# Layer borders of a two-part graph network: dense states asked a body ahead, edge path and state stores first in the last two steps, VectorE's loops at the head of a fetch block

## The chip, the cores and the metric

The kernel runs on one core of one Trainium2 chip. Its time is the device time of one execution in microseconds, the median of the runs shown. A core has five engines that run their own instruction streams and meet only at semaphores: TensorE (PE in the profile), VectorE (DVE), ScalarE (ACT), GpSimd (POOL) and SyncE (SP). In this kernel SyncE does nothing but issue DMAs, and GpSimd nearly nothing but indirect DMAs, eight or sixteen a step.

## What is computed

x holds 100,000 nodes of 64 features; 25,000 edges (src, dst) are sorted by dst, with 32 edge features each. Two residual parts follow one another.

```python
edge_index = jnp.stack([src, dst])
h = jnp.maximum(_layernorm(x, axis=-1), 0.0)
x = x + _L0_gnn_ref(h, edge_index, ...)      # gather, segment sum, two-layer perceptron
h = jnp.maximum(_layernorm(x, axis=-1), 0.0)
x = x + _L1_gnn_ref(h, edge_index, edge_attr_32, ...)
# _L1_gnn_ref, five layers:
for l in range(W1.shape[0]):
    h = _leaky(x @ W1[l] + b1[l]) @ W2[l] + b2[l]
    e = _leaky(edge_attr @ We1[l] + be1[l]) @ We2[l] + be2[l]
    msg = h[src] * e * dot_scale[l]
    agg = jax.ops.segment_sum(msg, dst, num_segments=n)
    out = x + agg * res_w[l]
    mu = jnp.mean(out, axis=-1, keepdims=True)
    var = jnp.mean(jnp.square(out - mu), axis=-1, keepdims=True)
    x = (out - mu) * jax.lax.rsqrt(var + LN_EPS) * ln_g[l] + ln_b[l]
```

The change touches the five layers (and the placement of all of VectorE's loops).

## The kernel before

The five layers (function `layers`) keep states for the edges' ends only, not for all nodes. The 25,000 edges are 25 bodies of 1024, numbered 0 to 24. For each edge a layer needs the state of its target ("dst"), which the previous layer wrote in this body's own rows, and of its source ("src"), which may stand in any body's rows. So a body first loads its rows of the state table `st_d` densely into `ST` (512 KB, `load_state` on SyncE), and GpSimd then overwrites the source half with eight indirect lookups (`look`, L1575). Layer 0 has no states yet: GpSimd gathers both ends from the node table, sixteen gathers a body (L1562). The last layer writes no states but scatters its rows into the output, eight indirect DMAs a body (L1586). Since a lookup may hit any body, no lookup of a layer may start before the last state store of the layer before.

Of a body, TensorE turns the source half (L1612) and the target half (L1623), applies the perceptron (L1631, L1638, L1640), VectorE multiplies by the edge factor (`msg`, L1887), makes running sums (`scan`, L1893) and adds, TensorE turns back (L1647, L1661), VectorE takes statistics (L1913, L1918) and a shift (L1871), and ScalarE applies the normalisation, source half (`apply_src`, L1787) and then target half (`apply_dst`, L1779), into `NS`, which SyncE stores (L1528 in layer 0, L1534 after it). That is the edge path. It waits on the layer's weights `wcur`, which VectorE copies at each layer's start (L2005, L2003).

Beside it, in layers 0 to 3, runs the node path, which computes rows of the output for nodes that no edge reaches: SyncE loads 1000 nodes (`load_nodes`, `XN`, L1518), VectorE takes statistics (L1946) and centres (L1954), TensorE turns the nodes (`n_in`, L1670) and makes products (L1684), ScalarE squares (L1808), VectorE reduces (L1964), then five rounds go between VectorE (`n_v`, L1974 to L1984) and ScalarE (`n_s`, L1816 to L1825), TensorE turns the result (`n_coef`, L1700), ScalarE copies it (`n_coef_set`, L1831), TensorE makes the output (`n_final`, L1704, L1706), VectorE scales and adds (`n_out`, `n_add`, L1991, L1996) and SyncE stores it (`store_nodes`, L1538).

The order on each engine is written by hand as a list of (ahead, step): in slot c the step runs for body c + ahead. `staged` turns such a list into a prologue, a hardware loop of four slots a turn and an epilogue. `all_layers` calls it for layer 0, for layers 1 to 3 in an outer hardware loop, and for layer 4. All engines and DMA queues work strictly in order, and every wait holds up what stands behind it. In the last slots of a layer only steps with little ahead are left, in the same order as in the loop; then the next layer's prologue begins.

SyncE seeds some semaphores with `CREDIT` by increments (L1494), and the output semaphores of three tables by eight real stores, each awaited (L1497 to L1504).

## Time and profile before

| | |
|---|---|
| median of 3 runs | 3708.52 us (3704.2 to 3714.52) |
| profiled execution | 3720.06 us, its span 3718.3 us |
| mean granted clock of TensorE | 0.822 |
| busy: PE, DVE, ACT, POOL | 66%, 66%, 54%, 55% |
| stage before the layers | to about 1202 us |
| layer 0 | 1202 to 1815 us |
| layers 1, 2, 3 | to 2257, 2699, 3139 us |
| layer 4 | to the end |

In a timeline row stand the start, the duration, the engine, the line of the kernel, what is written and read, the count, and in brackets how long the engine was idle before and what released it. "issue" as a releaser means that the profile shows nothing the engine waited for. SPq and POOLq are the instructions of the queues themselves. In a row of one line's instructions stand minimum, median and maximum in ns.

### The profile page before, as it was taken

To read this page: it belongs to the slowest core of one execution; us is meant where nothing else is said; L and a number is where in the kernel's file an instruction comes from. 1 tells how busy PE (TensorE), PEld (TensorE's weight loads), DVE (VectorE), ACT (ScalarE), POOL (GpSimd) and SP (SyncE) were. 2 spreads that over 40 slices of the span, in tenths; PEclk is the share of its full clock that TensorE was granted. 3 is DMA by queue.
4 is the path that set the end of the run, shared out by engine and by line. 5 is a ranking of instruction groups with operands and counts; after the bars stand their busy time and mean duration, and the time that the engine had idled before them with its cause. 6 is when DMAs were issued, how large, how long until landed. Compare 5 with 4: busy or idle time off the path is not lost.

```text
span 3718.3 us, 56392 instructions
## 1 busy us (share of the span) xinstructions
PE 2457.9 (66%) x11786; PEld 1312.0 (35%) x11786; DVE 2471.9 (66%) x9881; ACT 2004.3 (54%) x5224; POOL 2062.5 (55%) x2017
## 2 busy tenths in 40 slices
PE   3776777666998366667587775787757775444433
PEld 2433344332443133333244442444434443111111
DVE  3656666665777378878599995989869996322322
ACT  0222222224666388888477884877758785222222
POOL 3477777750000777776255543555355552777776
PEclk9988888878999578888799997999879997555555
DMA  7644454436775233333333332333233332111210
GB/s 285 194 122 116 120 138 120 118 82 200 253 255 197 82 115 117 128 120 113 105 103 121 115 101 89 111 113 121 84 99 121 121 112 98 60 57 59 64 54 22
DMA packets 285728, 446.50 MB, mean 120 GB/s; under 512 B 111955, under 2 KB 122551, under 8 KB 283444
## 3 DMA queue, kind: packets, MB, share of 16 engines
q1 hardware_dynamic: 191480, 374.78, 30.4%
q0 software_dynamic: 80000, 36.56, 6.4%
q10 hardware_dynamic: 14096, 33.75, 2.4%
q14 instruction: 133, 1.09, 0.1%
q8 instruction: 19, 0.31, 0.0%
HBM read 267.98 MB, written 202.86 MB: 127 GB/s over the span
## 4 chain that ended last, share of the span: by engine, by line
DVE 21%; PE 15%; ACT 13%; issue 10%; POOL 4%; DMA 3%; DVEq 0%; POOLq 0%; ACTq 0%; SPq 0%
DVE ly_WT L1964 6%; ACT ly_NS L1787 4%; ACT ly_NS L1779 3%; PE banks L1631 3%; DVE ly_t_st L1918 3%; POOL ly_X L1562 2%; POOL ly_ST L1575 2%; DVE ly_tn_st L1946 2%; PE banks L1706 2%; DMA ly_ST<-st_d,ly_gi 2%; PE bank L1661 2%; DVE ly_WT L1982 2%; ACT ly_ST L1766 1%; PE banks L1638 1%; PE banks L1612 1%
## 5 line engine op out<-in xcount | busy, mean ns | idle before, releaser
L1575 POOL DMA_INDIRECT ly_ST<-st_d,ly_gi x800 | 864.5, 1081 | 586.4 <-issue 306.4
L1562 POOL DMA_INDIRECT ly_X<-x_d,ly_gi x400 | 413.6, 1034 | 127.7 <-issue 127.4
L858 POOL DMA_INDIRECT agg_d<-fs_sums,fs_addi x200 | 330.8, 1654 | 148.6 <-issue 70.1
L1964 DVE TENSOR_REDUCE ly_WT<-ly_SQ 125x10 f32<-125x640 f32 x400 | 325.0, 812 | 119.7 <-ACT ly_SQ L1808 118.6
L1631 PE MATMUL banks<-ly_XT,wcur 64*128 64x512 f32 x500 | 184.0, 821 | 223.1 <-ACT ly_XDT L1744 223.1
L1684 PE MATMUL banks<-rhs,ly_TT 64*125 64x320 f32 x1600 | 329.9, 516 | 0.0
L1612 PE MATMUL banks<-ident,ly_ST 128*128 128x128 f32 x500 | 104.1, 346 | 296.7 <-DMA ly_ST<-st_d,ly_gi 272.5
L1918 DVE BATCH_NORM_STATS2 ly_t_st<-bank 128x6 f32<-128x64 f32 x1000 | 143.1, 215 | 223.2 <-PE bank L1661 223.1
L1808 ACT ACTIVATE ly_SQ<-banks 125x640 f32<-125x640 f32 x400 | 276.8, 693 | 22.9 <-PE banks L1684 19.8
L864 POOL DMA_INDIRECT flags<-in_x_dram,fs_gi x200 | 214.4, 1072 | 69.2 <-issue 50.2
L1779 ACT ACTIVATE ly_NS<-bank,ly_t_nb,ly_t_rs 128x64 f32<-128x64 f32 x800 | 248.7, 443 | 0.0
L1787 ACT ACTIVATE ly_NS<-bank,ly_t_nb,ly_t_rs 128x64 f32<-128x64 f32 x800 | 245.9, 406 | 0.0
L1586 POOL DMA_INDIRECT out_dram<-ly_XD,ly_li x200 | 198.3, 991 | 72.4 <-issue 65.0
L1887 DVE SCALAR_TENSOR_TENSOR ly_MSG<-banks,wcur,ly_E 128x512 f32<-128x512 f32 x125 | 93.8, 750 | 182.6 <-PE banks L1640 182.5
L1555 POOL COPY ly_gi<-srci 128x8 int32 (+1 forms) x25 | 6.0, 241 | 361.0 <-SPq L1494 360.9
L1183 PE MATMUL bank<-eat,wall 64*128 64x512 f32 x150 | 106.9, 799 | 147.1 <-ACT fs_E L911 147.1
L1638 PE MATMUL banks<-ly_XT,wcur 128*128 128x512 f32 x250 | 173.7, 783 | 41.0 <-ACT ly_HB L1749 33.8
L1684 PEld LDWEIGHTS banks<-rhs,ly_TT 64*125 64x125 f32 x1600 | 157.3, 211 | 123.0 <-issue 104.5
L1739 ACT ACTIVATE ly_XT<-banks,wcur 128x512 f32<-128x512 f32 x25 | 19.5, 778 | 330.3 <-PE banks L1612 307.5
L1612 PEld LDWEIGHTS banks<-ident,ly_ST 128*128 128x128 f32 x500 | 78.4, 181 | 337.3 <-DMA ly_ST<-st_d,ly_gi 310.9
L1749 ACT ACTIVATE ly_HB<-banks,wcur 128x1024 f32<-128x1024 f32 x125 | 139.3, 1114 | 86.8 <-PE banks L1631 86.8
L1704 PE MATMUL banks<-wrow,ly_SST 48*125 48x512 f32 x200 | 122.8, 696 | 83.4 <-ACT ly_SST L1831 83.4
(348 smaller groups left out, 6487.0 us busy)
## 6 DMA issues: line engine op xcount, KB each, us to landing
ly_ST<-st_d SPq DMA_DIRECT2D x100, 512.0 KB, 5.7
st_d<-ly_NS SPq DMA_DIRECT2D x77, 512.0 KB, 6.2
e_d<-fs_E SPq DMA_DIRECT2D x125, 256.0 KB
ly_E<-e_d SPq DMA_DIRECT2D x125, 256.0 KB, 8.1
st_d<-ly_NS SPq DMA_DIRECT2D x25, 1024.0 KB, 7.3
out_dram<-ly_ON SPq DMA_DIRECT2D x102, 250.0 KB
agg_d<-flags ACTq DMA_DIRECT2D x16, 1566.5 KB, 30.3
ly_XN<-x_d SPq DMA_DIRECT2D x100, 250.0 KB
```

Source lines behind the costliest of these rows:

```text
L858: pool.indirect_dma_start(out=agg_d, out_offset=bass.IndirectOffsetOnAxis(ap=addi[:, b.u, k:k + 1], axis=0), in_=sums[:, b.u, k, :], in_of ...
L864: pool.indirect_dma_start(out=G[:, b.w, k, :], out_offset=None, in_=x, in_offset=bass.IndirectOffsetOnAxis(ap=gi[:, b.w, k:k + 1], axis=0) ...
L1562: pool.indirect_dma_start(out=X1[:, b.w, k, :], out_offset=None, in_=x1_d, in_offset=bass.IndirectOffsetOnAxis(ap=gi[:, b.w, k:k + 1], axi ...
L1575: pool.indirect_dma_start(out=ST[:, b.w, k, :], out_offset=None, in_=st_rows, in_offset=bass.IndirectOffsetOnAxis(ap=gi[:, b.w, k:k + 1], ...
L1612: last = nc.tensor.transpose(IN[:, k * P:(k + 1) * P], ST[:, b.w, 2 * k:2 * k + 2, :].rearrange("p a f -> p (a f)"), ident[:])
L1631: last = nc.tensor.matmul(PS2[:, a * GRP:(a + 1) * GRP], wcur[a * F:(a + 1) * F, W1_C:W1_C + HID], XT[a * F:(a + 1) * F, b.u, :], start=Tr ...
L1684: last = nc.tensor.matmul(NODES[q % 2][0:CP, a * GRP:a * GRP + LEAD], TT[a * F:(a + 1) * F, b.w, q * CP:(q + 1) * CP], rhs[a * F:(a + 1) * ...
L1779: last = nc.scalar.activation(NS[:, b.u, ET + g, :], BACK_DST[:, g * F:(g + 1) * F], ACT.Identity, bias=t1["nb"][:, g:g + 1], scale=t1["rs ...
L1787: last = nc.scalar.activation(NS[:, b.u, g, :], BACK_SRC[:, g * F:(g + 1) * F], ACT.Identity, bias=t1["nb"][:, ET + g:ET + g + 1], scale=t ...
L1808: nc.scalar.activation(SQ[:, q % 2], NODES[q % 2][0:CP, :].rearrange("p (a c) -> p a c", a=2)[:, :, 0:LEAD], ACT.Square).then_inc(sn[f"sq{ ...
L1918: last = nc.vector.bn_stats(t1["st"][:, g, :], BACK_DST[:, g * F:(g + 1) * F])
L1964: nc.vector.tensor_reduce(WT[:, b.u, 2 * q:2 * q + 2, :, 0], SQ[:, q % 2].rearrange("p a (l f) -> p a l f", f=F), AX.X, ALU.add).then_inc( ...
```

## The change

- SyncE seeds `xd_out`, `st_out` and `on_out` by increments of 16; the eight stores go.
- The dense states of bodies 0 to 3 of the next layer are loaded in the last two slots of a layer (`load_ahead`), before its last two state stores; `load_state` then skips these bodies, and the first lookup of a layer waits for the state stores itself (`look`). GpSimd no longer waits for each layer's weights, and its wait for all output stores moves from the start of layer 4 to that layer's first `last_idx`, ahead of body 2's lookups.
- `tail`: in layers 0 to 3 the last two slots become one list of its own on all engines but GpSimd, with the edge path of bodies 23 and 24 first, then the node path.
```diff
-def staged(eng, count, *stages, layer=0, turn=4):
+def fetched(eng, lo, hi, long=False):
...
+    if eng.engine != mybir.EngineType.DVE:
+        return eng.Fori(lo, hi)
+    if long:
+        return eng.bass.Fori(lo, hi, engines=bass.OrderedEngineSet([eng.engine]), hint_back_edge=True)
+    return eng.bass.Fori(lo, hi, engines=bass.OrderedEngineSet([eng.engine]), head_slot={eng.engine: 0})
+
+def staged(eng, count, *stages, layer=0, turn=4, tail=None):
...
-    with eng.Fori(0, turns) as j:
+    with fetched(eng, 0, turns) as j:
         for c in range(turn):
             beside(c, j, 0, count)
-    for c in range(count - turn * turns):
-        beside(c, turns, 0, count - turn * turns)
+    left = count - turn * turns
+    for c in range(left - 2 if tail else left):
+        beside(c, turns, 0, left)
+    if tail:
+        stages = tail
+        beside(left - 2, turns, 0, left)
...
+            for k in (*xd_out, *st_out, *on_out):
+                sp.sem_inc(k, 16)
             sp.wait_ge(cleared, 1)
-            for w in range(4):
-                sp.dma_start(xd_d[w * P:(w + 1) * P, :], ...).then_inc(xd_out[w], 16)
-                sp.wait_ge(xd_out[w], 16)
...
+            def load_ahead(b):
+                if not final_body(b):
+                    return
+                stored = [b.value(("first four", u), b.layer * (16 * ((BODIES + 1 - u) // 2)) + 16 * 3) for u in (0, 1)]
+                rows = [b.value(("rows", w), ((b.layer % 2) * BODIES + w) * P) for w in range(4)]
+                turned = b.now
+                wait_apart(sp, sp_passed, (s["dst_turned"], turned))
+                for u in (0, 1):
+                    wait_apart(sp, sp_passed, (st_out[u], stored[u]))
+                for w in range(4):
+                    sp.dma_start(ST[:, w]..., st_d[bass.ds(rows[w], P), :]).then_inc(st_in[w], 16)
+
             def load_state(b):
+                if isinstance(b.i, int) and b.i < 4:
+                    return
...
-                       [(4, load_ea), (4, load_nodes), (4, load_state), (0, store_state), (0, store_nodes)],
+                       [(4, load_ea), (4, load_nodes), (4, load_state), (1, load_ahead), (0, store_state), (0, store_nodes)],
...
+                       tails=[[(1, load_ahead), (0, store), (1, store), (0, store_nodes), (1, store_nodes)] for store in (store_first, store_state)])
...
+                stored = [(st_out[u], b.value(("layer stored", u), b.layer * (16 * ((BODIES + 1 - u) // 2)) + 16)) for u in (0, 1)]
+                wait_apart(pool, passed, (s["idx"], b.now), (st_in[b.w], b.in4(skip=1)),
+                           *(stored if isinstance(b.i, int) and b.i == 0 else ()))
...
             def last_idx(b):
+                if isinstance(b.i, int) and b.i == 0:
+                    for u in (0, 1):
+                        pool.wait_ge(on_out[u], 16 * (L - 1) * ((BODIES + 1 - u) // 2) + 16)
...
-                pool.wait_ge(weights, l + 1)
+                pool.wait_ge(weights, 1)
...
+            closing = [(1, down), (1, back_src), (1, join), (1, first_dst), (0, n_coef), (0, n_final), (1, n_cross), (1, n_coef), (1, n_final)]
```

The tails of ScalarE and VectorE are written in the same way; ScalarE's is shown by its rows. First, ScalarE in a middle layer's last slot but one, from the copy of body 23's coefficients on, before (`ly_NS` are the normalised states, `ly_SST` the coefficients, `ly_LV` and `ly_SS` the node path's rounds):

```order
L1831 COPY ly_SST<-banks01 48x125
L1785 ISA
L1787 ACTIVATE ly_NS<-bank3,ly_t1_nb,ly_t1_rs 128x64 x8
L1779 ACTIVATE ly_NS<-bank2,ly_t1_nb,ly_t1_rs 128x64 x8
L1816 ACTIVATE ly_LV<-ly_RV 125x8
L1822 ACTIVATE ly_SS<-ly_LV 125x8
L1816 ACTIVATE ly_LV<-ly_RV 125x8
L1822 ACTIVATE ly_SS<-ly_LV 125x8
L171 ACTIVATE ly_t1_ln<-ly_t1_var,epsc 128x16
L173 ACTIVATE ly_t1_rs<-ly_t1_ln 128x16
```

And from the last square (`ly_SQ`) of body 24 on, now:

```order
L1838 ACTIVATE ly_SQ<-banks01 125x640
L1815 ISA
L1817 ACTIVATE ly_NS<-bank3,ly_t1_nb,ly_t1_rs 128x64 x8
L1809 ACTIVATE ly_NS<-bank2,ly_t1_nb,ly_t1_rs 128x64 x8
L188 ACTIVATE ly_t1_ln<-ly_t1_var,epsc 128x16
L190 ACTIVATE ly_t1_rs<-ly_t1_ln 128x16
L1815 ISA
L1817 ACTIVATE ly_NS<-bank3,ly_t1_nb,ly_t1_rs 128x64 x8
L1809 ACTIVATE ly_NS<-bank2,ly_t1_nb,ly_t1_rs 128x64 x8
L1861 COPY ly_SST<-banks01 48x125
L1848 ACTIVATE ly_LV<-ly_RV,eps2c 125x8
L1852 ACTIVATE ly_SS<-ly_LV 125x8
```

Both bodies' states are now made before the first coefficients are copied, and all rounds of the node path of body 24 stand behind them.

Then SyncE from the last two state stores of a middle layer to the loads of the last layer, before (`st_d<-ly_NS` is the state store, `out_0_dram<-ly_ON` the output store of the nodes, `ly_E2<-e_d` the edge factors, `ly_ST<-st_d` the dense states):

```order
L1534 DMA st_d<-ly_NS 128x1024
L1538 ISA
L1538 DMA out_0_dram<-ly_ON 125x512
L1532 REGISTER_ALU
L1534 ISA
L1534 DMA st_d<-ly_NS 128x1024
L1538 DMA out_0_dram<-ly_ON 125x512
L1485 REGISTER_ALU
L1485 COMPARE_AND_BRANCH
L1508 DMA ly_E2<-e_d 128x512
L1514 DMA ly_ST<-st_d 128x1024
```

And now:

```order
L1532 DMA ly_ST<-st_d 128x1024
L1558 REGISTER_ALU
L1560 ISA
L1560 DMA st_d<-ly_NS 128x1024
L1560 ISA
L1560 DMA st_d<-ly_NS 128x1024
L1564 ISA
L1564 DMA out_0_dram<-ly_ON 125x512 x2
L1502 REGISTER_ALU
L1502 COMPARE_AND_BRANCH
L1519 DMA ly_E2<-e_d 128x512 x4
```

The fourth dense load stands first here, three more ahead of it. Both state stores now go ahead of both output stores, and the loads of the next layer (in the middle layers edge factors and nodes by turns) stand behind the last output store, as before.

## Rows read from the trace of the kernel before

**Rows 1.** Timeline, start of layer stage: start us, us, engine, line, operation, count, idle.

```profile
1214.11 1.09 POOL L1562 DMA_INDIRECT ly_X<-x_d,ly_gi  x1 [9.57 <-issue]
```

**Rows 2.** One line's instructions, L1562, 1300 to 1760: count, durations ns, first and last start.

```profile
L1562 POOL DMA_INDIRECT ly_X<-x_d,ly_gi x336: 1000/1004/1881, 1299.2 to 1753.4; - x168
...
DMA to landing us min/median/max: 2.3/3.0/6.0
```

**Rows 3.** Timeline, VectorE, loop of layer 0.

```profile
1365.35 2.12 DVE L1876 BATCH_NORM_STATS2 ly_t_st<-ly_X 128x6 f32<-128x64 f32 x16 [1.14 <-DMA ly_X<-x_d,ly_gi]
...
1386.67 0.17 DVE L1974 SCALAR_TENSOR_TENSOR ly_RV<-ly_NV,ly_WT 125x8 f32<-125x8 f32 x1 [2.43 <-issue]
...
1651.45 0.17 DVE L1974 SCALAR_TENSOR_TENSOR ly_RV<-ly_NV,ly_WT 125x8 f32<-125x8 f32 x1 [2.65 <-issue]
```

**Rows 4.** One line's instructions, L1876, 1755 to 1800.

```profile
L1876 DVE BATCH_NORM_STATS2 ly_t_st<-ly_X x16: 203/214/217, 1761.2 to 1763.1; 128x6 f32<-128x64 f32 x16
```

**Rows 5.** Chain of waits in order of time, border near 2257.

```profile
2256.82 3.76 DMA st_d<-ly_NS
```

**Rows 6.** Timeline, all engines, second layer border.

```profile
2236.10 0.69 ACT L1808 ACTIVATE ly_SQ<-banks 125x640 f32<-125x640 f32 x1
...
2243.61 0.63 PE L1661 MATMUL bank<-ident,ly_XDT 128*128 128x128 f32 x4 [1.52 <-ACT ly_NS L1779]
...
2248.39 0.17 DVE L1871 SCALAR_TENSOR_TENSOR ly_t_nb<-ly_t_tw,ly_t_rs 128x16 f32<-128x16 f32 x1 [0.75 <-ACT ly_t_rs L173]
...
2249.82 0.20 DVE L1979 TENSOR_TENSOR ly_SV<-ly_SS 125x40 f32<-125x40 f32 x1 [0.59 <-ACT ly_SS L1822]
...
2251.69 0.26 ACT L1831 COPY ly_SST<-banks 48x125 f32<-48x125 f32 x1 [0.47 <-PE banks L1700]
...
2254.17 2.47 ACT L1779 ACTIVATE ly_NS<-bank,ly_t_nb,ly_t_rs 128x64 f32<-128x64 f32 x8
...
2257.64 0.28 SPq L1538 DMA_DIRECT2D out_dram<-ly_ON  x1
...
2259.16 0.48 SPq L1518 DMA_DIRECT2D ly_XN<-x_d  x1
...
2261.26 0.60 DVE L2005 COPY wcur<-wall 128x838 f32 x1 [3.65 <-issue]
...
2268.88 1.11 DVE L1946 BATCH_NORM_STATS2 ly_tn_st<-ly_XN 125x6 f32<-125x64 f32 x8 [7.02 <-DMA ly_XN<-x_d]
...
2270.83 1.44 POOL L1575 DMA_INDIRECT ly_ST<-st_d,ly_gi  x1 [8.27 <-DMA ly_ST<-st_d]
...
2271.50 1.09 PE L1670 MATMUL banks<-ident,ly_CT 125*128 125x125 f32 x4 [15.43 <-DVE ly_CT L1954]
...
2283.13 1.12 PE L1612 MATMUL banks<-ident,ly_ST 128*128 128x128 f32 x4 [10.54 <-DMA ly_ST<-st_d,ly_gi]
```

**Rows 7.** Groups by line, GpSimd, 3200 to 3680: count, busy us, mean ns, idle.

```profile
L1586 POOL DMA_INDIRECT out_dram<-ly_XD,ly_li x176 | 174.5, 992 | 50.5 <-issue 50.5
```

**Rows 8.** One line's instructions, L139, 1200 to 1240: GpSimd's queue.

```profile
L139 POOLq EVENT_SEMAPHORE  x2: 43/4465/8887, 1204.3 to 1222.5; - x2
```

**Rows 9.** One line's instructions, L1494: SyncE's increments.

```profile
L1494 SPq EVENT_SEMAPHORE  x86: 17/17/17, 1202.2 to 1207.6; - x86
```

**Rows 10.** DMA issues: count, KB each, median us from issue to landing.

```profile
ly_ST<-st_d SPq DMA_DIRECT2D x100, 512.0 KB, 5.7
...
fm_X<-in_x_dram SPq DMA_DIRECT2D x97, 256.0 KB, 2.9
```

**Rows 11.** Timeline, VectorE, last layer border.

```profile
3139.70 0.59 DVE L2003 COPY wcur<-wall 128x838 f32<-128x838 f32 x1
```

**Rows 12.** Timeline, TensorE, last layer border.

```profile
3160.48 1.09 PE L1612 MATMUL banks<-ident,ly_ST 128*128 128x128 f32 x4 [22.24 <-issue]
```

**Rows 13.** Timeline, GpSimd, last layer border.

```profile
3149.07 1.03 POOL L1575 DMA_INDIRECT ly_ST<-st_d,ly_gi  x1 [2.33 <-DMA ly_ST<-st_d]
...
3189.32 1.03 POOL L1586 DMA_INDIRECT out_dram<-ly_XD,ly_li  x1 [8.02 <-issue]
```

38 lines of the change are left out of this document (17 added, 21 removed).

## The prediction

> **What bounds the kernel now.** I read four views in this order: the page with its 40 slices, the timeline of the layer stage by engine, the chain of waits at each layer border, and single lines where a wait had to be dated. The reader is to see four different limits.
>
> In layer 0 GpSimd issues 16 gathers a body and never rests. From its first gather at 1214.11 to its last at 1753.4 [rows 1, 2] it issues 400 in 539.3 us, 21.6 us a body. VectorE is right behind it: at body 6 it still waits for the rows (1.14 us, idle before 1365.35) [rows 3]. Then comes a hole of 2.43 us with no releaser at 1386.67, and three more like it, the last of 2.65 us at 1651.45, four in all, one each time its four-body loop goes round [rows 3]. After the first of them VectorE waits for no gather again. It reads the last body's rows at 1761.2 [rows 4], though the last gather, issued at 1753.4 with a median landing of 3.0, was there at about 1756.4 [rows 2]: it is 4.8 us late.
>
> At a layer border everything stops. Body 24's states are stored at 2256.82 and land 3.76 later [rows 5]. Only then does SyncE ask for the next layer's dense states, and the first lookup starts at 2270.83; TensorE turns body 0 at 2283.13 [rows 6]. The borders near 1815 and 2699 look the same. The last layer is GpSimd's again: 176 scatters at 992 ns with 0.29 idle before each [rows 7], lookups between them, no other gap between scatter 0 and the last two bodies.
>
> **The change, part by part.**
>
> *Start of the layer stage.* Eight seed stores, each awaited, become eight increments. GpSimd's first gather waited 8.9 us, from 1204.3 to 1213.2 [rows 8], for the first seed store, and issued 0.9 later, at 1214.11 [rows 1]. Now the wait ends with SyncE's increments. 86 of them took 1202.2 to 1207.6 [rows 9], 0.063 each, and the new ones stand behind them, so the wait ends at 1207.7 and the gather starts at 1208.7: 5.4 us earlier. Since GpSimd bounds layer 0, all of it is kept. Bounds: 5 (VectorE's clears still run beside the first gathers) and 5.5. I take 5.4.
>
> *VectorE's layer-0 loop at a block's head.* I count 343 instructions in it. The four holes of 2.43 to 2.65 follow its back edges. If they go, about 10 us of VectorE's time goes, but GpSimd's 21.6 a body lies beneath: only the lateness of 4.8 can come back, less the 1 us by which VectorE followed landings at first. I take 3.8, bounds 0 and 4.8. By the Trainium skill, "Runtime: NRT & Kernel Launch", section on instruction fetch mechanics, an engine such as this holds two blocks of 256 instructions and a taken branch to a block outside them must fetch it first; 343 from slot 0 need two blocks. By that rule the holes vanish and the term is the same 3.8; the routing loop, which I count at 553, would still fetch, so I book nothing there.
>
> *Tail of a layer: edge path first.* Take the second border. ScalarE is free at 2236.8 (the square at 2236.10 and its 0.69) [rows 6]. It now applies body 23 at once, in two runs like the 2.47 at 2254.17: to 2241.7. TensorE's turn back of body 24, at 2243.61 before [rows 6], follows at 2241.8. From it to the shift at 2248.39 were 4.8 us; node work on VectorE stood between (body 23's add, body 24's third variance term) and is moved behind. I estimate it at 1.3 of these 4.8, so the shift is done at 2245.4. Two more such runs [rows 6] end at 2250.3, against 2256.64. The state store goes out 6.4 us earlier.
>
> *Dense states asked ahead.* Four loads of 512 KB, issued behind body 22's stores, cost nothing there: no instruction of body 23 or 24 waits for them. The first lookup now waits for the last store alone: 2250.4 + 3.8 [rows 5] + 0.9 as at the start = 2255.1, where 2270.83 stood. Lookups would let TensorE start 12.3 later (2270.83 to 2283.13) [rows 6], at 2267.4: 15.7 earlier.
>
> *What is late instead.* The node path of bodies 23 and 24 is now behind the edge path on ScalarE and VectorE. The coefficient copy of body 23 starts at 2250.3; from that copy (2251.69) to the output store (2257.64) are 5.95 [rows 6], so body 23's row is done at 2256.2. Then come body 24's first term and cross terms, an estimated 0.9, three rounds between VectorE and ScalarE (one ran from the shift at 2248.39 to 2249.82, at most 1.4; the two before it have shorter terms, so I take 1.2) [rows 6], 3.7 in all, and 1.9 from the last round to its copy (2249.82 to 2251.69): the copy is at 2262.7, the output store at 2268.6, against 2257.64, 11.0 later. Queued behind that store's wait on SyncE is the load of the next layer's first nodes; it was issued 1.5 after the store (2259.16) and is now issued at 2270.1. Queued behind the same adds on VectorE are the weights' copy, which TensorE waits for (2261.26, after a hole of 3.65), and the node statistics (2268.88) [rows 6], and TensorE turns the nodes before it turns body 0's states. The node load took 9.7 in the crowd (2259.16 to 2268.88) [rows 6]; a load of its size without a crowd 2.9 [rows 10]. I take 5.5: the four state loads are out of its way but the other loads are not, and it is near the 5.7 of a state load in the loop [rows 10]. Then 2275.6, 2.6 to the nodes' transpose (2268.88 to 2271.50), 1.1 for it: body 0 is turned at 2279.3 instead of 2283.13, a gain of 3.8, not 15.7. Ends: with 9.7 it is -0.4; with 2.9 the weights' copy, 2268.5 + 3.65 + 0.6, is as late, and the gain is 6.4. Three borders: 3 x 3.8 = 11.4, from -1 to 19. The hint for the outer loop is worth nothing as long as the node load is later.
>
> *Last border.* No nodes follow, so only the weights' copy stands. It began at 3139.70, with no hole before it [rows 11], and moves by 11.0 to 3150.7; TensorE turns body 0 at 3151.4 instead of 3160.48 [rows 12]. Lookups are there (first at about 3136.6, was 3149.07) [rows 13]. From here the steps to the first scatter are as before, so it moves by 9.1, from 3189.32 [rows 13] to 3180.2, and GpSimd's hole before it grows from 8.02 to over 11. The wait for all output stores, now in front of the third lookup group, ends at about 3157, when GpSimd comes there at 3158. Bounds: 5 (the node path later by 4 than I work out) and 12 (lookups bound).
>
> Sum: 5.4 + 3.8 + 11.4 + 9.1 = 29.7. The profiled execution took 3720.06 (span 3718.3), so 3690.4 for one like it; it was 11.5 above the median of the runs shown, 3708.52, and no row says that the gain differs there. I predict 3679.
>
> **The rivals.**
>
> *A, the node loads stay slow.* They still need 9.7 [rows 6], for eight loads are issued close together. Against it: the crowd was twice as large in bytes. The three middle borders then come 0.4 later each: 3708.5 - 5.4 - 3.8 + 1.2 - 9.1 = 3691.
>
> *D, slower.* The hint for the outer loop or the new place makes the inner loop of layers 1 to 3 (262 instructions, no hole at its back edges now) fetch as the layer-0 loop did. Four back edges x 3 layers x 3.1 (between the 2.65 of layer 0 and the outer loop's 3.65 [rows 3, 6]) and entries of 8 are +45: 3724. It ends slower than before once each of the twelve costs over 1.8, and by over 0.3% from 2.7. Against it: the inner loop has no such hole now and gets no longer.
>
> *E, the change doesn't do what it says.* The holes stay and the increments gain nothing; little but the last border counts: about 3700.
>
> **How the numbers follow.** Forecast 0.54 (own range 3670 to 3687), A 0.16, B 0.10, C 0.11, D 0.04, E 0.05. The time is the likeliest's, 3679. The range 3663 to 3697 holds all but D, E and the outer edges of A and C (each price above carries some 5 us). Faster by over 0.3% means below 3697.4 (0.3%, 11 us, is about what a measurement of this kernel tells from none): 0.54 + 0.10 + 0.11 and most of A, 0.89; D gives slower 0.04; the rest, 0.07, is within.
>
> **What would show it.** The first gather 5.4 earlier after the stage's start; no hole at VectorE's layer-0 back edges, and waits for gathered rows throughout; at each middle border a state store 6.4 earlier, the output store 11 later, lookups long done when body 0 is turned, and VectorE waiting for the node load; at the last, GpSimd idle over 11 before its first scatter. It is wrong if body 0 is turned when its lookups land (then C or better), if new holes without releaser stand on VectorE in layers 1 to 3 (B, D), or if the last layer's scatters no longer run back to back.

## The result, and the profile after

The changed kernel takes 3695.24 us (median of 6 runs, 3688.39 to 3702.97) where the kernel before takes 3713.31 beside it. The ratio is 0.9957, with an interval of 0.9941 to 0.9972: faster by 16 us, between 10 and 22. The forecast was 3679, a gain of 29.7 for the layers' changes worked out from the traces. The sign is as forecast and the time lies in the range, but the gain is little more than half of what was forecast; against the 3708.52 from which the forecast was worked out it is only 13.3 us, less than half. The profiled execution took 3696.37 (span 3694.8), granted clock 0.826.

All line numbers below are those of the changed kernel unless another is named. The start of the layer stage, timeline of GpSimd (start us, us, engine, line, operation, count, idle before and its releaser) answers [rows 1]; the second line is SyncE's new increments, which stand where the seed stores were awaited [rows 8, 9]:

```profile
1206.56 1.09 POOL L1589 DMA_INDIRECT ly_X<-x_d,ly_gi  x1 [4.09 <-issue]
...
L1514 SPq EVENT_SEMAPHORE  x8: 17/17/17, 1205.6 to 1206.0; - x8
```

The stage itself (ScalarE's table load) began at 1200.16, before at 1202.22, so the first gather leaves 6.40 behind it where it left 11.89: 5.5 us sooner. VectorE, changed kernel, timeline, in layers 0 to 3, answers [rows 3]:

```profile
1291.46 0.23 DVE L2007 SCALAR_TENSOR_TENSOR ly_RV<-ly_NV,ly_WT 125x8 f32<-125x8 f32 x1 [2.46 <-issue]
...
1380.18 0.17 DVE L2007 SCALAR_TENSOR_TENSOR ly_RV<-ly_NV,ly_WT 125x8 f32<-125x8 f32 x1 [2.44 <-issue]
...
1646.83 0.17 DVE L2007 SCALAR_TENSOR_TENSOR ly_RV<-ly_NV,ly_WT 125x8 f32<-125x8 f32 x1 [2.55 <-issue]
...
1860.29 0.17 DVE L2007 SCALAR_TENSOR_TENSOR ly_RV<-ly_NV,ly_WT 125x8 f32<-125x8 f32 x1 [2.44 <-issue]
...
2299.87 0.17 DVE L2007 SCALAR_TENSOR_TENSOR ly_RV<-ly_NV,ly_WT 125x8 f32<-125x8 f32 x1 [2.29 <-issue]
...
2734.53 0.17 DVE L2007 SCALAR_TENSOR_TENSOR ly_RV<-ly_NV,ly_WT 125x8 f32<-125x8 f32 x1 [2.51 <-issue]
```

All these rows are the same instruction, the first of the loop's body, and none waited for anything the profile shows. Two things are to be seen. The four holes at the back edges of layer 0's loop are still there (1380.18 to 1646.83). And there are four holes that the kernel before did not have, one at the entry of the loop in each of layers 0, 1, 2 and 3.

The second border, all engines, answers [rows 6]:

```profile
2228.59 0.68 ACT L1838 ACTIVATE ly_SQ<-banks 125x640 f32<-125x640 f32 x1
2229.18 2.46 ACT L1817 ACTIVATE ly_NS<-bank,ly_t_nb,ly_t_rs 128x64 f32<-128x64 f32 x8
...
2238.01 0.18 DVE L1904 SCALAR_TENSOR_TENSOR ly_t_nb<-ly_t_tw,ly_t_rs 128x16 f32<-128x16 f32 x1 [0.75 <-ACT ly_t_rs L190]
...
2240.62 2.51 ACT L1809 ACTIVATE ly_NS<-bank,ly_t_nb,ly_t_rs 128x64 f32<-128x64 f32 x8
...
2242.93 0.30 ACT L1861 COPY ly_SST<-banks 48x125 f32<-48x125 f32 x1
...
2246.93 1.03 POOL L1604 DMA_INDIRECT ly_ST<-st_d,ly_gi  x1 [26.24 <-DMA st_d<-ly_NS]
...
2255.31 0.26 ACT L1861 COPY ly_SST<-banks 48x125 f32<-48x125 f32 x1 [0.47 <-PE banks L1728]
...
2261.60 0.60 DVE L2038 COPY wcur<-wall 128x838 f32 x1 [0.36 <-issue]
...
2262.80 0.29 SPq L1544 DMA_DIRECT2D ly_XN<-x_d  x1
...
2269.87 1.11 DVE L1979 BATCH_NORM_STATS2 ly_tn_st<-ly_XN 125x6 f32<-125x64 f32 x8 [7.67 <-DMA ly_XN<-x_d]
...
2272.50 1.09 PE L1698 MATMUL banks<-ident,ly_CT 125*128 125x125 f32 x4 [12.81 <-DVE ly_CT L1987]
...
2273.38 1.06 PE L1640 MATMUL banks<-ident,ly_ST 128*128 128x128 f32 x4
```

The mark of both traces is ScalarE's last square (L1808 before, L1838 now), at 2236.10 before and 2228.59 now, so 7.51 is added to compare. The lookups, which ended the wait before, now begin 18.3 behind the mark, where they began 34.7 behind it, and TensorE's turn of body 0 (2273.38) shows no wait for them. The node load (`ly_XN`) ends it: issued 2262.80, used 2269.87. The hole of 3.65 ahead of the weights' copy is 0.36.

The last border, timeline of TensorE and GpSimd, answers [rows 11 to 13]:

```profile
3121.84 1.03 POOL L1604 DMA_INDIRECT ly_ST<-st_d,ly_gi  x1 [26.28 <-DMA st_d<-ly_NS]
...
3136.83 1.12 PE L1640 MATMUL banks<-ident,ly_ST 128*128 128x128 f32 x4 [2.12 <-DVE wcur L2036]
...
3165.15 1.03 POOL L1618 DMA_INDIRECT out_dram<-ly_XD,ly_li  x1 [11.16 <-issue]
```

The table gives, for each border, the time from the mark to TensorE's turn of the next layer's body 0 in eight kernels (all read from timelines like the ones above; the last six are the experiments told below).

| kernel | border 1 | 2 | 3 | last |
|---|---|---|---|---|
| before | 47.8 | 47.0 | 46.9 | 42.2 |
| changed | 44.3 | 44.8 | 44.2 | 33.5 |
| plain loops | 43.8 | 45.2 | 45.9 | 33.3 |
| plain, state loads late | 56.2 | 56.1 | 56.4 | 52.3 |
| two announced loops | 44.5 | 46.1 | 46.7 | 33.5 |
| + nodes ahead | 36.3 | 39.4 | 39.3 | 32.7 |
| + layers' loop announced | 36.4 | 36.7 | 36.8 | 33.2 |
| + coefficients early | 35.9 | 33.6 | 33.6 | 33.0 |

### The profile page after: what moved, and what is told of

It reads as the page before. It is cut to its first block, busy times and chain, and to the rows that moved or that the text cites. A ratio compares the mean times of both kernels' runs of the same rounds, so it can differ in the third digit from the quotient of the medians.

```text
span 3694.8 us, 56441 instructions
## 1 busy us (share of the span) xinstructions
PE 2459.8 (67%) x11786; PEld 1313.2 (36%) x11786; DVE 2470.6 (67%) x9881; ACT 2002.2 (54%) x5224; POOL 2069.9 (56%) x2017
## 4 chain that ended last, share of the span: by engine, by line
DVE 22%; ACT 16%; PE 15%; issue 9%; POOL 3%; DMA 2%; DVEq 0%; ACTq 0%; POOLq 0%; SPq 0%
DVE ly_WT L1997 6%; ACT ly_NS L1817 4%; ACT ly_NS L1809 4%; PE banks L1659 3%; DVE ly_t_st L1951 3%; PE banks L1734 2%; DVE ly_tn_st L1979 2%; ACT ly_ST L1796 2%; PE banks L1732 2%; PE bank L1689 2%; POOL ly_ST L1604 2%; DVE ly_WT L2015 2%; PE banks L1666 1%; DMA ly_ST<-st_d,ly_gi 1%; PE banks L1668 1%
## 5 line engine op out<-in xcount | busy, mean ns | idle before, releaser
L1838 ACT ACTIVATE ly_SQ<-banks 125x640 f32<-125x640 f32 x400 | 276.5, 692 | 18.6 <-PE banks L1712 14.0
```

The source lines that it names most:

```text
L1838: nc.scalar.activation(SQ[:, q % 2], NODES[q % 2][0:CP, :].rearrange("p (a c) -> p a c", a=2)[:, :, 0:LEAD], ACT.Square).then_inc(sn[f"sq{ ...
```

## The experiments

Ratios are to the kernel before, measured beside each. One such ratio is known to about 0.0015, some 5 us, so two kernels that differ by less than about 7 us are told apart by their traces, if at all.

**Plain loops.** In the changed kernel both uses of the new loop form are undone:

```diff
-    with fetched(eng, 0, turns) as j:
+    with eng.Fori(0, turns) as j:
-            with fetched(eng, 1, L - 1, long=True) as l:
+            with eng.Fori(1, L - 1) as l:
```

> The changed kernel with VectorE's loops in their plain form again: no loop head is set to the head of a fetch block, and the back edge of the layers' loop is not announced. All moves at the borders and the cleared start stay. Theory 1: what eats the gain of the borders are the stalls at the entries of VectorE's loops in the changed kernel (2.46 us at 1291.46 ahead of layer 0, 2.44, 2.29 and 2.51 us at 1860.29, 2299.87 and 2734.53 in layers 1 to 3, 1.17 us at 128.25 in routing). Then they go, the borders' savings come through, and this kernel is 7 to 12 us faster than the changed one: about 3685 us. The hole of 3.6 us at the back edge of the layers' loop returns, but costs nothing, since the node load ends after it. Theory 2: the entry stalls lie beside slack and the gain of the borders was never there; then this kernel is within 3 us of the changed one, about 3695 us.

Measured: 3691.58 us, ratio 0.9946 (0.9932 to 0.9960), 4 us better than the changed kernel's 0.9957, within the uncertainty of the two and less than the 7 to 12 of theory 1. The trace has no hole at any loop entry. From the stage's start to the end it took 2485.8 us (1205.90 to 3691.7), the changed kernel 2494.6 (1200.16 to 3694.8). That leans to theory 1, but alone it does not settle it. TensorE's node turns of bodies 1 and 2 of layer 1 show the place, first in this kernel, 17.43 apart:

```profile
1847.39 0.59 PE L1698 MATMUL banks<-ident,ly_CT 125*128 125x125 f32 x4
...
1864.82 0.59 PE L1698 MATMUL banks<-ident,ly_CT 125*128 125x125 f32 x4
```

and in the changed kernel, 21.75 apart, with the entry's hole between them:

```profile
1844.04 0.59 PE L1698 MATMUL banks<-ident,ly_CT 125*128 125x125 f32 x4
...
1865.79 1.04 PE L1698 MATMUL banks<-ident,ly_CT 125*128 125x125 f32 x4
```

The same interval in layers 1, 2 and 3 is 18.2, 18.5 and 17.5 us in the kernel before, 17.4, 17.5 and 17.4 here, and 21.8, 21.0 and 21.6 in the changed kernel. The interval after it is 16.8, 16.0 and 15.8 before, 16.2, 16.9 and 15.8 here, and 16.0, 15.1 and 15.7 in the changed kernel: in layer 2 up to 1.7 us of the loss may be made up there, in the others little.

The interval grows by more than the hole. In the changed kernel TensorE stands still behind it (its coefficients pass through VectorE and ScalarE) and then takes 1.76 and 2.07 us for products that take 1.12 and 1.14 here. The changed kernel's rows, then those of this one:

```profile
1861.38 1.76 PE L1732 MATMUL banks<-wrow,ly_SST 48*125 48x512 f32 x2 [2.77 <-ACT ly_SST L1861]
1863.07 2.07 PE L1734 MATMUL banks<-rlast,ly_TT 128*125 128x128 f32 x8
```

```profile
1861.84 1.12 PE L1732 MATMUL banks<-wrow,ly_SST 48*125 48x512 f32 x2 [0.97 <-ACT ly_SST L1861]
1862.89 1.14 PE L1734 MATMUL banks<-rlast,ly_TT 128*125 128x128 f32 x8
```

The granted clock of TensorE is 0.54 from 1861.4 to 1866.0 in the changed kernel, nearly all of it at the lower of its two levels, and 1.00 from 1861.8 to 1866.0 here. So in layer 1 the entry costs its hole and, on top of it, slower products behind TensorE's wait. At seven of the nine entries with a set inner head in all traces the second of these products takes 1.30 to 2.07 us; without such a head it does so at 2 of 33, and everywhere else takes 1.14.

**The loop form alone.** The kernel before with `fetched` put in and nothing else:

```diff
-    with eng.Fori(0, turns) as j:
+    with fetched(eng, 0, turns) as j:
-            with eng.Fori(1, L - 1) as l:
+            with fetched(eng, 1, L - 1, long=True) as l:
```

> The kernel before with one part of the change alone: VectorE's loop heads at the head of a fetch block, and the back edge of the layers' loop announced. Theory 1: the part costs time, by a stall of about 2.4 us at each of the entries of layers 1 to 3 and one at layer 0, while the four holes of layer 0's loop stay at 2.4 to 2.9 us: slower than the kernel before by 5 to 10 us, about 3720 us. Theory 2: the entries are hidden, within 3 us of the kernel before. A third, the one that the prediction took: the holes of layer 0's loop vanish and this is 3.8 us faster.

Measured: 3717.62 us, ratio 1.0022 (1.0014 to 1.0031), so 8 us slower. The holes of layer 0 stay at 2.46 to 2.73, the entries of layers 1 to 3 show 2.60, 2.54 and 2.65, and the interval from body 1 to body 2 is 21.2, 20.2 and 20.3. Theory 1 holds, and the third, the one of the prediction, falls. Over the whole of layers 1 to 3 the loss is added up below, under "Inner heads put back".

**Every loop announced.** Where the changed kernel sets a head, the back edge is announced instead:

```diff
-    return eng.bass.Fori(lo, hi, engines=bass.OrderedEngineSet([eng.engine]), head_slot={eng.engine: 0})
+    return eng.bass.Fori(lo, hi, engines=bass.OrderedEngineSet([eng.engine]), hint_back_edge=True)
```

> The changed kernel with every loop of VectorE that had a set head announced at its back edge instead, as the layers' loop is. Theory 1: the announcement does for a short loop what it did for the layers' loop (3.65 us to 0.36 us at 2261), so the four holes of layer 0's loop and the five of routing fall from 2.0 to 2.9 us to under 1 us, the entries' stalls go as well, and the middle layers' inner loop, which showed no back-edge hole, stays as it is: 3 to 5 us faster than the plain form of the changed kernel, about 3681 us. Rival: the announcement of a target that is far nearer than the layers' loop's is not acted on in time or is fetched for nothing; then the holes stay and the time is that of the plain form, about 3685 us, or it disturbs the resident inner loop and the time is above that of the changed kernel.

Measured: 3703.27 us, ratio 0.9986 (0.9977 to 0.9994): 15 us slower than the plain form. Half of theory 1 held: no hole over 1 us is left at a back edge of layer 0's loop or of routing, nor at an entry. But the outer loop's back edge, announced here as in the changed kernel, has its hole again (2.76 at 2264.87 and 2.69 at 2702.12, ahead of the weights' copy); the inner loop within it is announced too, which it is in no other run. At the borders this hole costs nothing yet, since the node load ends later. And VectorE's timeline has new holes where a loop is left, here behind the inner loops of layers 1 and 3:

```profile
2190.94 0.18 DVE L2012 TENSOR_TENSOR ly_SV<-ly_SS 125x24 f32<-125x24 f32 x1 [4.25 <-issue]
...
3068.23 0.18 DVE L2012 TENSOR_TENSOR ly_SV<-ly_SS 125x24 f32<-125x24 f32 x1 [4.20 <-issue]
```

With the one of layer 2 (1.56 at 2629.03) they are 10.0 us; where the other 5 are is not settled. A further hole stands where the routing loop is left (5.99 at 872.21). The price of an announced loop is thus paid at its exit, and the middle layers' inner loop, which had no back-edge hole to lose, only pays.

**The increments alone.** The kernel before with the seed stores replaced:

```diff
+            for k in (*xd_out, *st_out, *on_out):
+                sp.sem_inc(k, 16)
             sp.wait_ge(cleared, 1)
-            for w in range(4):
-                sp.dma_start(xd_d[w * P:(w + 1) * P, :], X1[:, w, ET:, :].rearrange("p g f -> p (g f)")).then_inc(xd_out[w], 16)
...
```

> The kernel before with one part of the change alone: the eight stores in a row that seeded the semaphores of the target rows, the states and the output at the start of the layers are replaced by increments. Theory: the first gather leaves 5.5 us earlier from the stage's start (1214.11 against 1202.22 before, 1206.56 against 1200.16 after) and the whole stage follows, so that it is 5.4 us faster than the kernel before, about 3708 us. Rival: layer 0 is bound by VectorE and by its holes, or the gathers that leave sooner wait sooner elsewhere, and less than 2 us comes through.

Measured: 3704.89 us, ratio 0.9988 (0.9979 to 0.9997), 4.5 us faster; the first gather leaves 6.42 behind the stage's start (1208.00 and 1201.58). The theory (5.4 us) lies inside the interval of 1 to 8 us; the rival, under 2 us, is unlikely but not excluded by it.

**Announce only the loops with holes.** Plain form, with the back edge announced in the routing loop and layer 0's loop alone:

```diff
-    with fetched(eng, 0, turns) as j:
+    with (fetched(eng, 0, turns, long=True) if turn == 4 and isinstance(layer, int) and layer == 0 else eng.Fori(0, turns)) as j:
-            with fetched(eng, 1, L - 1, long=True) as l:
+            with eng.Fori(1, L - 1) as l:
```

> The changed kernel with plain loops on VectorE (no set heads, the layers' loop not announced), but with the back edge announced in the two kinds of loop that show holes at it: the routing loop and layer 0's loop. The run with every loop announced showed no hole at these back edges, and new ones where an announced loop is left: 5.99 us at 872.21 (the node MLP), 4.25, 1.56 and 4.20 us at 2190.94, 2629.03 and 3068.23 (the inner loop of layers 1 to 3). Theory: an announced back edge keeps a loop's code in place and makes what follows the loop late, so this kernel has neither the holes of layer 0 and routing nor those at the exits of the middle layers: 2 to 5 us faster than the plain form of the changed kernel, about 3687 us. Rival: the holes of layer 0 lie beside slack (body 0 of layer 1 turned 629.3 us after the stage's start with all loops announced and 631.4 us in the plain form), and the time is that of the plain form within 2 us.

Measured: 3690.69 us, ratio 0.9939 (0.9926 to 0.9953), 3 us better than the plain form, which the uncertainty covers. The holes of layer 0 and routing are gone, those of the middle exits too; one stays where the node MLP begins behind the routing loop (5.62 at 873.04). Whether the four holes of layer 0 were worth anything is not told by this run.

**The next layer's nodes ahead.** On top of that, the last body of a layer gets a fifth buffer, so that slot 0 is free for the next layer's first node load, and that load is moved ahead of the last two output stores:

```diff
-        XN = sb("XN", [CP, 4, NB, F])
+        XN = sb("XN", [CP, 5, NB, F])
...
+            def load_next(b):
+                sp.wait_ge(sn["centred"], b.now)
+                sp.wait_ge(sn["row"], b.oldest)
+                row0 = b.value("next layer's nodes", ((b.layer + 1) % (L - 1)) * (BODIES * CHAIN))
+                sp.dma_start(XN[:, 0], x1_d[bass.ds(row0, CHAIN), :].rearrange("(p g) f -> p g f", g=NB)).then_inc(xn_in[0], 16)
...
-                       tails=[[(1, load_ahead), (0, store), (1, store), (0, store_nodes), (1, store_nodes)] for store in (store_first, store_state)])
+                       tails=[[(1, load_ahead), (0, store), (1, store), (1, load_next), (0, store_nodes), (1, store_nodes)] for store in (store_first, store_state)])
```

> The kernel with the two announced loops, and the node rows of the next layer's first body loaded ahead: the last body of a layer gets a fifth buffer of node rows, so that the load of the next layer's body 0 leaves right behind the last state store instead of behind the last output store. Theory 1: at the three middle borders the next layer's start waits for that load alone (node statistics idle 7.67 us until it lands at 2269.87, VectorE free since 2262.2). Then they start at once behind the copy of the weights and body 0 turns 7 us earlier at each of three borders (lookups end at 2257.6 and their rows are there by 2260.6): 18 to 22 us faster than the kernel with the two announced loops alone, about 3668 us. Theory 2: the lookups' rows or the edge rows of body 0 end within a few us of the node load, and not more than 3 us per border come through, at most 9 us in all.

Measured: 3673.36 us, ratio 0.9886 (0.9871 to 0.9901), 20 us better than the kernel it builds on. Theory 1 holds. Second border, SyncE's queue, VectorE and TensorE:

```profile
2237.97 0.30 SPq L1555 DMA_DIRECT2D ly_XN<-x_d  x1
...
2254.55 0.69 DVE L2041 TENSOR_TENSOR ly_ON<-ly_ON,ly_XN 125x512 f32<-125x512 f32 x1
2258.01 0.60 DVE L2050 COPY wcur<-wall 128x838 f32 x1 [2.77 <-issue]
2258.53 1.10 DVE L1991 BATCH_NORM_STATS2 ly_tn_st<-ly_XN 125x6 f32<-125x64 f32 x8
...
2262.02 1.06 PE L1652 MATMUL banks<-ident,ly_ST 128*128 128x128 f32 x4
```

The load leaves 20.6 us before it is needed, and the node statistics follow the weights' copy without a wait. The borders are 8.2, 6.7 and 7.4 us shorter (table). So the wait that set the middle borders of the changed kernel was the node load. What is late now is the copy of the weights, and 2.77 of that is the hole at the outer back edge, which the changed kernel had removed where it was worth little.

**State loads late.** The plain form without the four loads asked a body ahead:

```diff
-        [(4, load_ea), (4, load_nodes), (4, load_state), (1, load_ahead), (0, store_state), (0, store_nodes)],
+        [(4, load_ea), (4, load_nodes), (4, load_state), (0, store_state), (0, store_nodes)],
...
```

> The plain form of the changed kernel without the four state loads asked a body ahead: bodies 0 to 3 of a layer load their states in its prologue, as before the change, behind the last output store. The edge path and the state stores stay first in the last two bodies. Theory: the order of the tail alone is worth less than nothing, since it moves the output store from 21.5 to 32.7 us behind the border's mark and with it the state loads; body 0 of a middle layer then turns at about its load at 2263.4 + 5.7 + eight lookups of 1.34 + 2.3 = 2282, 9 us later than now, and body 0 of the last layer some 15 to 19 us later: slower than the plain form by 40 to 46 us, about 3735 us. Rival: the order of the tail carries the gain by itself, since the stores land sooner, and this kernel is within 5 us of the plain form.

Measured: 3749.87 us, ratio 1.0097 (1.0078 to 1.0115), 56 us slower than the plain form and 36 slower than the kernel before, more than the 40 to 46 expected. The borders are 12.4, 10.9, 10.5 and 19.0 longer than in the plain form (table). The second border, TensorE:

```profile
2297.73 1.12 PE L1638 MATMUL banks<-ident,ly_ST 128*128 128x128 f32 x4 [10.90 <-DMA ly_ST<-st_d,ly_gi]
```

Body 0 waits for its lookups again. The order of the tail alone is a loss: it pays only together with the loads asked ahead.

**Outer loop announced.** The kernel with the nodes ahead, and the layers' loop in the changed kernel's form:

```diff
-            with eng.Fori(1, L - 1) as l:
+            with fetched(eng, 1, L - 1, long=True) as l:
```

> The kernel with the node rows of the next layer's first body loaded ahead (and the routing and layer 0 loops announced), plus the announced back edge of the layers' loop, which the changed kernel has. Theory: with the node load gone from the borders, the copy of the weights starts them, and it comes 2.77 and 2.63 us late by the hole at the back edge of the layers' loop (2258.01 and 2689.63); announced, that hole falls to 0.4 us, as in the changed kernel, so what cost nothing there is now worth 2 x 2.3 = 4.6 us: about 3669 us. Rival: the lookups' rows end at about 2254, or PE's first turn waits for something else that ends right behind; then under 2 us.

Measured: 3667.43 us, ratio 0.9866 (0.9847 to 0.9885), 7 us better, with the interval of the step including 0. The trace has what was expected: the second and third border are 2.7 and 2.5 us shorter (table), the first and last, which cross no back edge, are not. A new hole of 1.84 us without releaser stands in the last layer (3134.69), behind the exit of the announced outer loop, and one of 2.03 to 2.39 in three of the four runs below; the last layer's length, 556.2 to 560.9 us in these five, does not show its price.

```profile
2252.30 0.60 DVE L2050 COPY wcur<-wall 128x838 f32 x1 [0.36 <-issue]
```

**Coefficients early.** One move in ScalarE's tail:

```diff
-            closing = [(0, apply_src), (0, apply_dst), (1, rstd(S2)), (1, apply_src), (1, apply_dst), (0, n_coef_set),
+            closing = [(0, apply_src), (0, apply_dst), (0, n_coef_set), (1, rstd(S2)), (1, apply_src), (1, apply_dst),
```

> The same with one move in ScalarE's tail: the copy of body 23's coefficients goes ahead of body 24's norm and apply instead of behind them (ScalarE stands idle 3.35 us until 2231.37 there, and the coefficients are ready at 2229.5; the copy now runs at 2236.95). Theory: VectorE's node work of body 24 waits for body 23's output through that copy, so the whole node tail comes up to 5 to 6 us sooner at each of the four borders, and the copy of the weights with it, until the rows of body 0's lookups (2254 in the kernel with the node load ahead) end the start instead: 3 to 6 us at each of three borders and up to 5 at the last, 12 to 20 us faster than the kernel of the run before, about 3654 us. Rival: the lookups are already within 2 us of the copy of the weights and take over at once: at most 6 us in all. A second: the node steps then fall beside the apply of body 24 on ScalarE and delay the second state store and with it the lookups: no gain.

Measured: 3664.60 us, ratio 0.9862 (0.9843 to 0.9880). The theory's 12 to 20 us fell, the first rival held: the weights' copy comes 5.6 to 6.5 us sooner behind the mark at all borders, but the borders are only 0.5, 3.1, 3.2 and 0.3 us shorter: at the first three TensorE's turn now waits for the lookups' rows (at the last no releaser is shown). TensorE, second border:

```profile
2246.15 1.09 PE L1710 MATMUL banks<-ident,ly_CT 125*128 125x125 f32 x4 [5.04 <-DVE ly_CT L1999]
2249.64 1.12 PE L1652 MATMUL banks<-ident,ly_ST 128*128 128x128 f32 x4 [2.40 <-DMA ly_ST<-st_d,ly_gi]
```

**Heads outside the layers.** The same with heads set for the routing loop and the node MLP's loop, and only layer 0's loop and the layers' loop announced:

```diff
+    with (fetched(eng, 0, turns, long=place == 0) if place in (0, None) else eng.Fori(0, turns)) as j:
```

(`place` is 0, 1 or 2 for the loops of layer 0, of the middle layers and of the last layer, and unset elsewhere.)

> The same as the run before, with the routing loop and the node MLP's loop in the form of the changed kernel (head at the head of a fetch block) instead of an announced routing loop and a plain node MLP loop; layer 0's loop stays announced, the inner loop of layers 1 to 3 and the last layer's loop plain. Theory 1: set heads cost little here, one entry of 1.1 us, while the announced routing loop leaves a hole of 5.6 us where the node MLP starts (873.04 and 878.42); the layer stage started at 1200.2 and 1201.3 with set heads, at 1201.6 to 1207.9 plain and at 1204.1 to 1209.5 announced, so 2 to 4 us faster than the run before. Theory 2: VectorE does not bound these stages, the starts differ by chance, and the time is the same within 1.5 us.

Measured: 3655.40 us, ratio 0.9844 (0.9826 to 0.9863), the fastest of all: 58 us faster by its ratio than the kernel before (61 by the medians), and about 42 by the ratios than the changed kernel. Against the run before the step is 0.0018 with overlapping intervals. The layer stage began at 1201.60 against 1202.64, so only 1 us of it stands where the edit is; the rest of the difference lies in the layers, which the edit doesn't touch. The routing loop's five holes are back (2.14 to 2.72 us) although its head is set. Neither theory is settled.

**Inner heads put back.** In that fastest kernel, the inner loop of layers 1 to 3 gets its set head again:

```diff
-    with (fetched(eng, 0, turns, long=place == 0) if place in (0, None) else eng.Fori(0, turns)) as j:
+    with (fetched(eng, 0, turns, long=place == 0) if place in (0, 1, None) else eng.Fori(0, turns)) as j:
```

> The fastest kernel so far (heads set for routing and the node MLP, layer 0's loop announced, nodes loaded ahead, coefficients early), with one thing of the changed kernel put back: the inner loop of layers 1 to 3 on VectorE has its head at the head of a fetch block. Theory: its entry stall of 2.3 to 2.6 us returns in each of three layers, right behind the start of a layer, where VectorE is on the chain between body 0 and body 2 (in the changed kernel body 2 turned 22.2 us behind body 1 in layer 1, in the kernel before 18.2 us): slower by 7 to 9 us, a ratio to the kernel before of 0.986 to 0.987 against 0.9844. Rival: VectorE makes up for it within the layer, under 2 us in all.

Measured: 3666.68 us, ratio 0.9875 (0.9857 to 0.9894), 0.0031 or 11 us slower. The interval from body 1 to body 2 goes from 18.1, 17.7 and 17.5 to 21.5, 20.6 and 20.2, in sum 9.0. The entry is back in VectorE's timeline:

```profile
1851.65 0.17 DVE L2019 SCALAR_TENSOR_TENSOR ly_RV<-ly_NV,ly_WT 125x8 f32<-125x8 f32 x1 [2.91 <-issue]
```

The loss stays to the end of the layer. From the turn of body 0 to the next border's mark, layers 1 to 3 together take 1180.4, 1186.1 and 1183.7 us in the three traces with set inner heads (changed, form alone, this one), and 1171.9 to 1176.7, on average 1174.0, in the nine experiments with a plain inner loop. That is about 9 us, 3 a layer. With the inner loop announced it is 1184.2. Only the kernel before falls out, with 1182.4: its profiled execution was 11.5 us above its median, so its trace flatters the changed kernel there.

**First head put back.** In the same fastest kernel, layer 0's loop gets a set head instead of its announcement:

```diff
-    with (fetched(eng, 0, turns, long=place == 0) if place in (0, None) else eng.Fori(0, turns)) as j:
+    with (fetched(eng, 0, turns) if place in (0, None) else eng.Fori(0, turns)) as j:
```

> The fastest kernel so far with the other thing of the changed kernel put back: layer 0's loop on VectorE has a set head instead of an announced back edge. Theory: its entry stall of 2.5 us and its four holes of 2.4 to 2.9 us return. In the changed kernel they stood there as well, and body 0 of layer 1 turned 633.8 us behind the stage's start against 631.4 in the plain form and 624.4 to 629.3 with the announced one: slower by 4 to 6 us, a ratio of 0.9855 to 0.986. Rival: layer 0 is bound by the gathers that GpSimd issues, and the holes cost under 2 us.

Measured: 3658.30 us, ratio 0.9856 (0.9841 to 0.9871), 0.0012 or 4.5 us slower, which the uncertainty covers; the ratio is the one that the theory gave. In the trace the five holes are back (2.71 at the entry, then 2.56 to 2.89), yet body 0 of layer 1 turns 619.7 us behind the stage's start, with the loop announced 619.4. That seems to speak for the rival, but the gathers hide something: GpSimd's last gather leaves 544.6 us behind the stage's start here and 546.9 in the fastest kernel. From the last gather to the mark of border 1 it is 38.7 us here and 36.3 there, and over all traces 36.6 to 42.6 us in the seven with the holes and 34.9 to 36.3 in the seven with the loop announced. Without the holes VectorE waits for gathered rows at most bodies, 20 of 25 in the fastest kernel, as in this row of it:

```profile
1468.03 2.12 DVE L1921 BATCH_NORM_STATS2 ly_t_st<-ly_X 128x6 f32<-128x64 f32 x16 [2.26 <-DMA ly_X<-x_d,ly_gi]
```

So the holes do make VectorE late behind the gathers, 2.4 us in this pair. How much of it the whole kernel pays is not settled: the time speaks for some 4.5 us, the pair of traces for 0.2, and the gathers' own length varies by 6 us between traces of the same gathers.

## Why the prediction was right and where it was wrong

Three steps failed. The holes of layer 0's loop were to vanish (3.8 us) and stayed. The loop entries were put at nothing in the sum and cost some 9 to 10 us. The node load at the middle borders was put at 5.5 us and took 7.1. The prediction had named new holes on VectorE in layers 1 to 3 as a sign that it is wrong, and they are there. The start, the order of events at the borders and the last border came as worked out.

| term | forecast | shown |
|---|---|---|
| start of the stage | 5.4 | 5.5 by the trace; 4.5 by its own run |
| holes of layer 0 | 3.8 | 0: they stayed |
| three middle borders | 11.4 | 3.5 + 2.2 + 2.7 = 8.4 |
| last border | 9.1 | 8.7 |
| loop entries (interval from body 1 to body 2, against the kernel before) | 0 (rival B: 8) | -(3.6 + 2.5 + 4.1) = -10.2 |
| sum | 29.7 | 12.4 |

The sum shown lies within the measured 10 to 22 us, 3.6 below the ratio's 16. It is 17.3 below the forecast: 10.2 by the entries, 3.8 by layer 0, 3.0 by the node load at the middle borders, the rest small.

*The start* was right in mechanism and, within the 1 to 8 us of its own run, in size.

*The layer-0 loop at a block's head failed as a step.* The prediction took, from the rule in the Trainium skill, "Runtime: NRT & Kernel Launch", section on instruction fetch mechanics, that 343 instructions from a block's start stay in place in two blocks of 256. The trace disagrees with that conclusion: the first of the four holes is 2.44 at 1380.18 and the last 2.55 at 1646.83, where they were 2.43 and 2.65 [rows 3]. The loops fetch as much code as ever. The row of the code queue on the profile's page (packets, MB, share of 16 engines) of the changed kernel, where the kernel before had 133 packets:

```profile
q14 instruction: 139, 1.13, 0.1%
```

The same row of the fastest kernel, with layer 0's loop announced:

```profile
q14 instruction: 110, 0.90, 0.1%
```

And of the kernel that differs from it only by a set head on that loop:

```profile
q14 instruction: 132, 1.08, 0.1%
```

The set head costs 22 packets of 8 KB (1.08 MB less 0.90) over the announcement. So the announced loop is fetched less and the aligned one is not: it is not enough where the loop begins. That what is fetched behind the loop's end while it runs pushes its head out, and that the announcement stops this, would fit both; it was not tested by itself. Whether the 3.8 us would have come had the holes gone is open. That VectorE runs 4.8 us late behind the gathers [rows 2, 4] was read rightly, and where the holes are gone the way from the last gather to the mark is 2.4 us shorter in the closest pair; between 0.2 us (by that pair's turn of body 0) and 4.5 (by its times) the runs do not decide.

The cost on TensorE is larger than the hole, 2.5 to 4.1 us in the interval between bodies 1 and 2: behind its wait TensorE's products mostly run at a lower clock (see the plain loops above). The kernel before with the form alone (+8 us), the fastest kernel with it (+11 us) and the layers' lengths (9 us) put it at about 3 us a layer.

*The middle borders* went as worked out, step by step, in the old clock (7.51 added): the shift at 2245.5 where 2245.4 was forecast; the end of the state's apply 2250.6 (2250.3); first lookup 2254.4 (2255.1); body 24's coefficient copy 2262.8 (2262.7); node load issued at 2270.3 (2270.1). The step that missed is the duration of that load: 7.07 us from issue to its use (2262.80 to 2269.87), not 5.5. Between the ends of 2.9 and 9.7 I went by the nearness to a load in the loop, but it was issued among three more of its kind and four edge loads, and the middle of the two ends, 6.3, would have been nearer. It costs 1.6 a border, and the turn came 2.2 us sooner instead of 3.8. The run with that load out of the way confirms what it stood for.

*The last border* was right: the weights' copy 11.0 later was forecast, and it is 11.4 (32.84 behind the mark against 21.43), the turn 8.7 earlier instead of 9.1, GpSimd's hole before the first scatter 11.16 ("over 11"), and from the turn of body 0 to the end of the span the last layer takes 558.0 us, before 557.8.

*The outer loop's announcement* was booked at nothing as long as the node load is later. Beside the plain form it shows 0.4 and 1.7 us at the two borders that it touches, too little to tell; with the node load gone it is worth 2.7 and 2.5.

The chances put 0.10 on the entries' stall and counted it as a case by itself, with all the rest as forecast. Two independent mechanisms of one edit (holes that go, holes that come) should have been weighed against each other in the sum.

## What to carry to other kernels

Loop placement is paid at edges. In no run here did a set head remove a back-edge hole, and where the loop is entered on a busy engine it brought a new one; look for the entry it creates. Announcing the back edge removed the holes of the loops that showed them; do not announce a loop that shows none, nor an inner loop inside an announced one before the outer's hole has been looked at again, and look at what follows each exit. At a border where several chains meet, remove the last one and read off the next (here the lookups, the node load, the hole ahead of the weights' copy, the lookups again). The rows gave the steps of the node load and of the outer hole to about 1 us a border; for the late state loads and the early coefficients they were off by up to 3 us a border and more. Moving the critical stores first helps only if the loads that follow them in the same queue are moved as well.

## What the runs showed of the hardware that I had not expected

- A loop of 343 instructions whose head was set at a block's start fetched its code again at each turn (holes of 2.44 to 2.91 us), while the announced one did not (110 packets of code instead of 132).
- A set head costs 2.3 to 2.9 us at each entry of the loops of layers 0 to 3 and 1.1 to 1.2 at routing's; at the node MLP's and the last layer's loop no hole over 1 us shows. An announced back edge costs 1.6 to 6.0 us where the loop is left, and in layer 0 less than 1.
- The hole at the back edge of the long outer loop is 2.5 to 4.7 us without an announcement and 0.33 to 0.37 with one, but 2.7 to 2.8 in the one run in which the inner loop inside it is announced too.
- Behind a wait of 2.77 us TensorE's granted clock was 0.54 for 4.6 us, where it was 1.00 behind a wait of 0.97, and a group of eight products took 2.07 us instead of 1.14.
- A load of 250 KB issued with seven others took 7.1 us to its use, one of 256 KB in its loop 2.9 [rows 10].
